# One layer with two attentions and a feed-forward: last value tile split by query columns, a transposes chunk behind the second scores, latent work grouped by step

**Profiler page.** How to read it: one execution, slowest core, us unless ns; L and a number is a source line. 1 busy time by engine, 2 the same in 40 slices (tenths; PEclk the granted TensorE clock), 3 DMA queues, 4 the chain that set the end, 5 groups by cost and what they waited for, 6 DMA issues and landing times. The chain is left out here.

```text
span 2013.3 us, 45528 instructions
## 1 busy us (share of the span) xinstructions
PE 1911.3 (95%) x16192; PEld 1179.1 (59%) x16192; DVE 1244.3 (62%) x2123; ACT 831.1 (41%) x1888; POOL 670.0 (33%) x670
## 2 busy tenths in 40 slices
PE   3899999999999999999799999999999999899998
PEld 3566666666666666666355555555555555455544
DVE  7555555555555555554457777777777775369874
ACT  5455555555555555555322222222222222132111
POOL 4666666676677666663100000000000000000000
PEclk9899999999999999999899999999999999799999
DMA  4333333343333333331321111211111111020000
GB/s 142 95 109 99 93 110 114 109 116 113 114 108 111 97 92 115 110 97 44 109 78 56 61 61 52 69 52 56 42 53 42 51 37 32 0 74 6 11 11 16
DMA packets 119340, 148.77 MB, mean 74 GB/s; under 512 B 49088, under 2 KB 81472, under 8 KB 119296
## 3 DMA queue, kind: packets, MB, share of 16 engines
q1 hardware_dynamic: 113152, 115.45, 19.7%
q0 software_dynamic: 6144, 32.79, 4.8%
HBM read 106.50 MB, written 35.40 MB: 70 GB/s over the span
## 5 line engine op out<-in xcount | busy, mean ns | idle before, releaser
L1442 DVE CUSTOM_DVE_ANT_0 shift<-scores,maskrow 128x1601 f32<-128x1601 f32 x256 | 467.7, 1827 | 401.6 <-PE scores L1348 401.6
L1483 ACT ACTIVATE probsT<-tring 128x512 f32<-128x512 f32 (+1 forms) x896 | 452.5, 573 | 380.7 <-PE tring L1361 380.7
L1264 POOL TENSOR_SCALAR shift<-shift,negmax 128x1601 f32<-128x1601 f32 x256 | 411.2, 1607 | 300.3 <-DVE negmax L1442 298.5
L504 PE MATMUL rope_ps<-xT,wslot 128*128 128x512 f32 x1024 | 462.2, 594 | 4.0 <-DMA wslot<-in_wq_rope 4.0
L1361 PE MATMUL tring<-ident,shift 128*128 128x128 f32 x3072 | 390.1, 277 | 0.0
L1361 PEld LDWEIGHTS tring<-ident,shift 128*128 128x128 f32 x3072 | 332.3, 141 | 69.9 <-issue 54.4
L504 PEld LDWEIGHTS rope_ps<-xT,wslot 128*128 128x128 f32 x1024 | 185.3, 191 | 190.6 <-issue 190.5
L485 POOL COPY vpair<-vnat 64x32 f32 (+1 forms) x256 | 53.0, 207 | 698.7 <-PE out_ps L537 645.8
L1384 PE MATMUL opsum<-probsT,vslot 128*17 128x256 f32 (+1 forms) x3328 | 243.1, 381 | 7.9 <-ACT outslot L1495 1.6
L1348 PE MATMUL scores<-kslot,qslot 96*128 96x512 bf16 (+1 forms) x1024 | 218.7, 336 | 21.9 <-DVE negmax L1442 6.0
L691 ACT ACTIVATE aprobs<-aprobs 128x512 f32<-128x512 f32 x128 | 80.6, 630 | 355.4 <-DVE aprobs L614 355.4
(11 more groups left out here) (150 smaller groups left out, 1941.2 us busy)
## 6 DMA issues: line engine op xcount, KB each, us to landing
kparts_scratch<-kpart POOLq DMA_DIRECT2D x48, 400.2 KB, 4.6
kslot<-kparts_scratch SPq DMA_DIRECT2D x128, 150.1 KB
wslot<-in_wq_rope SPq DMA_DIRECT2D x64, 256.0 KB, 2.8
vslot<-in_ctx_v SPq DMA_DIRECT2D x128, 110.5 KB, 5.3
kfull<-in_ctx_kT POOLq DMA_DIRECT2D x16, 800.5 KB, 8.9
kslot<-kparts_scratch SPq DMA_DIRECT2D x128, 100.1 KB
wdeq_scratch<-wdone SPq DMA_DIRECT2D x28, 256.0 KB, 2.0
wslots<-wdeq_scratch SPq DMA_DIRECT2D x28, 256.0 KB, 2.8
```

What stands on the lines that cost most here:

```text
L504: last = nc.tensor.matmul(rope_ps[half][:], wslot[s][:, ch, :], xT[:, ch, half * 512:(half + 1) * 512], start=(ch == 0), stop=(ch == DC - 1))
L1264: g.tensor_scalar(shift[j][:, 0:CTX_LEN], shift[j][:, 0:CTX_LEN], -1.0, negmax[:, j:j + 1], ALU.mult, ALU.add).then_inc(moved, 1)
L1442: v.tensor_tensor_reduce(out=shift[j][:, 0:CTX_LEN], in0=sc_flat[:, 0:CTX_LEN], in1=maskrow[:], scale=-1.0, scalar=3.0e38, op0=ALU.add, op ...
L1483: a.activation(dst, src, ACT.Exp).then_inc(exped, 1)
```

**Old kernel.**

- median of three runs: 2016.0 us (2015.59 to 2017.11)
- profiled execution, its own time: 2014.89 us
- its span: 2013.3 us
- granted TensorE clock, mean: 0.987 of full speed
- TensorE matmul busy: 1911.3 us, 95% of the span
- VectorE, ScalarE, GpSimd busy: 1244.3, 831.1, 670.0 us
- TensorE busy from 300 to 600 us (cross attention): 292.74 of 300 us
- TensorE busy from 1300 to 1650 us (latent): 350.00 of 350 us

**Task.**

```python
x = x + xattn(layernorm(x), ctx, ctx, mask)   # x (16, 64, 512), ctx (16, 1601, 128): 8 kv heads x 4, head 16
x = x + latent_attn(layernorm(x))             # 128 heads, latent 64, rope 64
x = x + ffn(layernorm(x))                     # fp8-rounded weights and rows, 512 -> 1792 -> 512

# cross attention                             # latent attention, per head
scores = einsum('bsgrd,btgd->bgrst', q, k)/4  # scores = (q_c . k_c + (x Wq_rope) . k_r) / scale
probs  = softmax(scores + mask)               # attn = softmax(scores)
out    = einsum('bgrst,btgd->bsgrd', probs, v)# out = attn @ v_c, then out @ Wo
```

**Modification.** In the cross attention's value product, the thirteenth key tile is no longer one matmul of 256 query columns on column group 0 but four matmuls of 64 query columns, one on each column group. The third chunk of the first half's transposes is issued behind the second scores. In the latent stage the order of each engine's step changes: TensorE does both heads' transposes back together, both heads' scores in the step of their own rope projection, by halves of tokens, and both heads' value products one after the other; VectorE and ScalarE follow this order.

```diff
--- before.py
+++ after.py
@@ -48,6 +48,7 @@
 HALVES = 2 * NI
 COL_TILES = 4
 OUT_ROWS = 32 * COL_TILES
+LAST_COLS = 2 * P // COL_TILES
 FULL_CHUNKS = (NT - 1) // 4
 CHUNKS = 2 * FULL_CHUNKS + 1
 RING = 3
@@ -506,19 +507,22 @@
                                             start=(ch == 0), stop=(ch == DC - 1))
                 last.then_inc(rope_ready[half], 1)

-            def score(q, s, h):
-                if h == 0:
-                    pe.wait_ge(c_loaded[s], 32 * (q - s) + 64)
-                ready = rope_act if h == 0 else rope_dve
+            def score(q, s):
+
+                pe.wait_ge(c_loaded[s], 32 * (q - s) + 64)
                 for half in range(2):
-                    pe.wait_ge(ready[half], q + 1)
-                wait_count(pe, shifted[h], q)
-                for b in range(BATCH):
-                    tok = slice(b * SEQ, (b + 1) * SEQ)
-                    rows = slice((b % 2) * SEQ, (b % 2 + 1) * SEQ)
-                    last = nc.tensor.matmul(score_ps[h][rows, b // 2, :], q_rows[h][s][:, tok], k_rows[h][s][:, tok],
-                                            start=True, stop=True)
-                last.then_inc(scored[h], 1)
+                    pe.wait_ge(rope_act[half], q + 1)
+                    pe.wait_ge(rope_dve[half], q + 1)
+                    for h in range(2):
+                        if half == 0:
+                            wait_count(pe, shifted[h], q)
+                        for b in range(half * PAIRS, (half + 1) * PAIRS):
+                            tok = slice(b * SEQ, (b + 1) * SEQ)
+                            rows = slice((b % 2) * SEQ, (b % 2 + 1) * SEQ)
+                            last = nc.tensor.matmul(score_ps[h][rows, b // 2, :], q_rows[h][s][:, tok],
+                                                    k_rows[h][s][:, tok], start=True, stop=True)
+                        if half == 1:
+                            last.then_inc(scored[h], 1)

             def turn(q, h):
                 pe.wait_ge(exped[h], q + 1)
@@ -548,22 +552,19 @@
                 if new:
                     rope(q, s, 0)
                 if not (first or second):
-                    values(q - 2, s, 0)
-                if not first and old:
-                    score(q - 1, 1 - s, 0)
-                if not (first or second):
                     back(q - 2, 0)
-                    turn(q - 2, 1)
-                if new:
-                    rope(q, s, 1)
-                if not (first or second):
-                    values(q - 2, s, 1)
-                if not first and old:
-                    score(q - 1, 1 - s, 1)
-                if not (first or second):
                     back(q - 2, 1)
                 if not first and old:
                     turn(q - 1, 0)
+                if new:
+                    rope(q, s, 1)
+                if not first and old:
+                    turn(q - 1, 1)
+                if new:
+                    score(q, s)
+                if not first and old:
+                    values(q - 1, 1 - s, 0)
+                    values(q - 1, 1 - s, 1)

             pe.wait_ge(out_cleared, 1)
             step(0, 0, first=True)
@@ -636,29 +637,22 @@
                 v.tensor_copy(probsT[h][:], tr_ps[h][:]).then_inc(pt_ready[h], 1)

             def step(q, s, first=False, second=False, new=True, old=True, piece=None, j=0):
-                mid = not (first or second)
+                if not first and old:
+                    for h in range(2):
+                        row_max(q - 1, h)
+                        shift(q - 1, h)
+                if piece is not None:
+                    weights(piece, j, ((0, 1, 2), (5, 6))[s])
                 if new:
                     rope_copy(q, s, 0)
-                if not first and old:
-                    row_max(q - 1, 0)
-                if mid:
-                    inverse(q - 2, 0)
-                    output(q - 2, 0)
-                if not first and old:
-                    shift(q - 1, 0)
-                if piece is not None:
-                    weights(piece, j, ((0, 1, 2), (5, 6))[s])
-                if mid:
-                    turned_copy(q - 2, 1)
+                if not (first or second):
+                    for h in range(2):
+                        inverse(q - 2, h)
+                        output(q - 2, h)
                 if new:
                     rope_copy(q, s, 1)
                 if not first and old:
-                    row_max(q - 1, 1)
-                if mid:
-                    inverse(q - 2, 1)
-                    output(q - 2, 1)
-                if not first and old:
-                    shift(q - 1, 1)
+                    turned_copy(q - 1, 1)
                 if piece is not None:
                     weights(piece, j, ((3, 4), (7, 8))[s])

@@ -700,19 +694,19 @@
                 nc.scalar.copy(probsT[h][:], tr_ps[h][:]).then_inc(pt_ready[h], 1)

             def step(q, s, first=False, second=False, new=True, old=True):
-                if new:
-                    rope_copy(q, s, 0)
+                if not first and old:
+                    exp(q - 1, 0)
                 if not (first or second):
                     take(q - 2, 0)
-                if not first and old:
-                    exp(q - 1, 0)
-                if new:
-                    rope_copy(q, s, 1)
-                if not (first or second):
                     take(q - 2, 1)
                 if not first and old:
                     exp(q - 1, 1)
+                if new:
+                    rope_copy(q, s, 0)
+                if not first and old:
                     turned_copy(q - 1, 0)
+                if new:
+                    rope_copy(q, s, 1)

             step(0, 0, first=True)
             step(1, 1, second=True)
@@ -1349,11 +1343,11 @@
                                             start=True, stop=True)
                 last.then_inc(scored, 1)

-            def turn(i, k, h):
+            def turn(i, k, h, chunks=range(FULL_CHUNKS)):

                 j = (2 * k + h) % 4
                 pe.wait_ge(moved, 2 * i + h + 1)
-                for ch in range(FULL_CHUNKS):
+                for ch in chunks:
                     chunk = h * FULL_CHUNKS + ch
                     wait_count(pe, exped, CHUNKS * i + chunk - RING + 1)
                     for q in range(4):
@@ -1378,12 +1372,15 @@
                 pe.wait_ge(v_loaded[s], 8 * (i - s) + 16)
                 wait_count(pe, o_done, 2 * i)
                 pe.wait_ge(exped, CHUNKS * i + CHUNKS)
-                for tile in range(NT):
-                    rows = P if tile < NT - 1 else LAST_T
+                for tile in range(NT - 1):
                     at = 32 * (tile % COL_TILES)
-                    last = nc.tensor.matmul(opsum[at:at + HD + 1, 0:2 * P], vslot[s][0:rows, tile, :],
-                                            probsT[s][0:rows, tile, :], start=(tile < COL_TILES),
-                                            stop=(tile >= NT - COL_TILES))
+                    nc.tensor.matmul(opsum[at:at + HD + 1, 0:2 * P], vslot[s][:, tile, :], probsT[s][:, tile, :],
+                                     start=(tile < COL_TILES), stop=False)
+                for part in range(COL_TILES):
+                    at = 32 * part
+                    cols = slice(part * LAST_COLS, (part + 1) * LAST_COLS)
+                    last = nc.tensor.matmul(opsum[at:at + HD + 1, cols], vslot[s][0:LAST_T, NT - 1, :],
+                                            probsT[s][0:LAST_T, NT - 1, cols], start=False, stop=True)
                 last.then_inc(pv_done, 1)

             def back(i, k):
@@ -1402,10 +1399,11 @@
                 if out:
                     pv(i - 2, k - 2)
                 if trans:
-                    turn(i - 1, k - 1, 0)
+                    turn(i - 1, k - 1, 0, (0, 1))
                 if score:
                     qk(i, k, 1, loads)
                 if trans:
+                    turn(i - 1, k - 1, 0, (2,))
                     turn(i - 1, k - 1, 1)
                     turn_last(i - 1, k - 1)
                 if out:
```

**Forecast.** TensorE was taken to set the pace in both touched stages. From 2016 us, 36 (value product), 8 (moved chunk) and 23 (latent grouping), together 67, were subtracted: 1949 us, range 1927 to 1976.

**Effect.** Change in run time: -3.2%.

| | before | after |
|---|---|---|
| median, runs side by side | 2016.55 us (4 runs) | 1951.89 us (4 runs, 1949.11 to 1954.53) |
| ratio, 95% interval | | 0.9679 [0.9662, 0.9695] |
| span of the profiled execution | 2013.3 us | 1947.4 us |
| first to last value product record, cross attention | 65.9 to 955.2 us | 65.3 to 922.1 us |
| first to last rope record, latent stage | 1008.1 to 1713.2 us | 975.4 to 1659.5 us |

The kernel became 64.7 us faster. The spans split it nearly in half: the first rope record comes 32.7 us earlier, and the latent stage from there to the next stage's first transpose takes 694.1 us instead of 727.4, another 33.3.

A forecast was written before the change was run, and what follows sets the result against it.

The forecast's parts named there:

- The value product: Cross attention: splitting the last tile by columns over four groups saves 0.28 us a step (0.17 to 0.33), 36 us in all.
- The price of weight loads: Cross attention, slower case (slower 0.04): small value records each expose a 98 ns weight load, adding 44 us; 2060 us in all.
- The moved chunk: Cross attention: 0.46 us of work moved to cover the first scores' wait for VectorE's minimum; 8 of 21.9 us idle regained.
- The latent grouping: Latent stage: tile shape changes fall from six to three a step, about 0.12 us each, over 64 steps 23 us.
- The new wait of the scores: Latent stage: scores behind their step's second rope copy (0.70 us), covered by transposes and the scores needing only the first copy.

**Why the prediction came out near the measured time, and which step of it failed.**

The forecast was 1949 us and the measurement 1951.89, but that the sum came so near is luck: two errors of opposite sign cancelled. The moved transposes chunk was put 13.8 us too low, and 12.3 us that came back at the end of the latent stage were not in the sum.

What made the kernel faster: the split of the last value tile by query columns, 36.8 us with nothing else changed, and the latent stage's new order, 32.9 us alone. The moved transposes chunk cost 5.8 us alone (2021.45 beside 2015.62 us).

- The value product. The prediction took 0.28 us a step for spreading the thirteenth tile over four column groups, 36 us in all. It measured 0.30 us from the first value record to the next operation (1.83 to 1.53), and the kernel with the split alone was 36.8 us faster. The price of weight loads that it named as the way to a slower kernel did not come: eight records of 64 columns took 0.23 us to the next operation, though each weight load is recorded with 98 ns.
- The moved chunk is the step that failed. The prediction saw 21.9 us idle ahead of the scores, waiting in part for VectorE's minimum, and took 8 us of them as gain. The wait did go (21.9 to 7.0 us) and the kernel with the chunk alone became slower. From the start of the product back to the next value product there is a second way of the same length: product back, VectorE's reciprocal, ScalarE's scaling of the outputs, value product. It takes 1.51 us in the kernel before and 1.52 with the chunk moved. TensorE only waited in another place, ahead of the value product (idle there 7.9 us before, 40.3 after). With the scaling moved from ScalarE to VectorE right behind the reciprocal, that idle time between 70 and 900 us fell from 38.0 to 15.3 us and the kernel from 1951.89 to 1929.19 us, so the way over the scaling does bound the step. The scaling also stands behind the exponentials in ScalarE's queue, which end within 0.2 us of the reciprocal; which of the two holds it was not isolated. The loss lies in the stretch from value product to product back, 0.05 us a step longer; which of the transposes' starts makes it was not isolated.
- The latent grouping was sized too small, 23 us for 33. The steady part was right: three changes of tile shape fewer at 0.12 us gave 23 us, and the steps measured 21.0 us less from the first to the last rope record. Two more such changes put into the changed kernel cost 0.13 us each, with no wait for data. What was left out is the end of the stage: scores and value products now come a step earlier, so less work is left behind the last rope record (158 matmul records in the window before, 113 in the one after), and only 10.0 us instead of 22.3 lie between it and the next stage. In the kernel before TensorE had gaps of up to 2.7 us there, and behind the first of them its granted clock was at 0.50 of full speed (1719 to 1736 us of the span), the lower of its two levels of 1.2 and 2.4 GHz, 0.61 in the mean of the stretch; after, it ran at 1.00, the upper level. How much of the 12.3 us is the clock and how much the waits was not isolated.
- The new wait of the scores for their own step's rope copies was held to be covered, and it is: in the steady latent steps after, TensorE shows no wait for data ahead of the scores.

| us | predicted | measured |
|---|---|---|
| split of the last tile | -36 | -36.8 (alone) |
| moved chunk | -8 | +5.8 (alone) |
| latent order, first to last rope record | -23 | -21.0 (trace) |
| latent order, end of the stage | not named | -12.3 (trace) |
| sum | -67 | -64.7 (full change) |

**What to carry to other kernels.**

A remainder tile that runs alone on one column group can be divided by its moving columns over all of them: here four groups took the product from 1.83 to 1.53 us, and the extra weight loads did not show. An idle time ahead of one operation is a gain only if no second chain ends at the same place: measure from an operation ahead of the wait to one well behind it, and look for what else ends just in time. Where TensorE is never idle, order still counts, by the changes of tile shape a step; and issuing scores and value products a step earlier also shortened the end of the loop, by 12.3 us here.

**What the runs showed of the hardware that was not expected.**

A change of TensorE's tile shape (128 columns to 32 and back) cost 0.13 us each time in the latent step, even when all operands were ready. Records of 64 f32 columns with 17 weight columns went through at 29 ns each (eight in 0.23 us). At the end of the latent stage of the kernel before, 32 score records took 1.91 us from the first to the next operation (1719.15 to 1721.06 us) at a granted clock of 0.50, the lower level, behind a value product ahead of which TensorE had been idle for 2.71 us; in the steady step, at 1.00, they took 1.08 us.
